# Denominators of five late sets taken straight from the probabilities in the last group of an attention kernel

### What does this kernel compute?

```python
scores = jnp.einsum('bhqd,bhkd->bhqk', q, k) / math.sqrt(HEAD_DIM)
scores = jnp.where(causal[None, None, :, :], scores, jnp.float32(-1e+20))
attn = jax.nn.softmax(scores, axis=-1)
out = jnp.einsum('bhqk,bhkd->bhqd', attn, v)
```

### Which lines change?

In the last group, sets 12, 14, 16, 18 and 19 of the 20 are no longer summed by GpSimd. TensorE multiplies ones with both halves of each of their steps directly, right behind that step's product with the values, so the accumulation in PSUM holds the same terms. GpSimd skips these sets; the count of finished sums and the choice of the slot of `sums` go by the number of sums made (`sums_made`), and ScalarE, before it overwrites a slot of `probs`, waits for the sum only where there is one.

```diff
+DIRECT = [len(SETS) - k for k in (8, 6, 4, 2, 1)]
+
+
+def unsummed(g, j):
+
+    return g == GROUPS - 1 and j in DIRECT
+
+
+def sums_made(g, j):
+
+    return g * len(SETS) + sum(not unsummed(g, k) for k in range(j + 1))
...
             def set_sum(g, j):
 
-                q = g * len(SETS) + j
+                q = sums_made(g, j) - 1
...
                 if q >= SUM_SLOTS:
-                    g_old, j_old = divmod(q - SUM_SLOTS, len(SETS))
-                    pool.wait_ge(batch_done, g_old * NS + SETS[j_old][-1] + 1)
+                    pool.wait_ge(batch_done, last_use[q - SUM_SLOTS] + 1)
...
-            for g in range(GROUPS):
-                for j in range(len(SETS)):
-                    set_sum(g, j)
+            summed = [(g, j) for g in range(GROUPS) for j in range(len(SETS)) if not unsummed(g, j)]
+            last_use = [g * NS + SETS[j][-1] for g, j in summed]
+            for g, j in summed:
+                set_sum(g, j)
...
-                    act.wait_ge(sum_done, g_old * len(SETS) + SET_OF[s_old] + 1)
+                    if not unsummed(g_old, SET_OF[s_old]):
+                        act.wait_ge(sum_done, sums_made(g_old, SET_OF[s_old]))
...
+            def straight(g, s):
+
+                c, i = STEPS[s]
+                n = g * NS + s
+                for k in range(2):
+                    lo = P if i == c and k == 1 else 0
+                    for h in range(GROUP):
+                        mm = nc.tensor.matmul(od_ps[h * HD:(h + 1) * HD, 1, lo:QW], ones[:],
+                                              probs[:, n % SLOTS, k, h, lo:QW], start=False, stop=s in LAST_OF and k == 1)
+                return mm
+
             def products(g, s):
                 mm = values(g, s)
-                if s == SETS[SET_OF[s]][-1]:
+                if unsummed(g, SET_OF[s]):
+                    mm = straight(g, s)
+                elif s == SETS[SET_OF[s]][-1]:
                     mm = denominators(g, s)
                 mm.then_inc(batch_done, 1)
```

### Where does the old version spend its time?

How to read it: one execution, slowest core, us unless ns; L and a number is a source line. 1 busy time by engine, 2 the same in 40 slices (tenths; PEclk the granted TensorE clock), 3 DMA queues, 4 the chain that set the end, 5 groups by cost and what they waited for, 6 DMA issues and landing times. The chain is left out here.

```text
span 3590.5 us, 62180 instructions
## 1 busy us (share of the span) xinstructions
PE 3407.1 (95%) x25088; PEld 2360.7 (66%) x25088; DVE 2269.7 (63%) x3912; ACT 1413.4 (39%) x1660; POOL 2236.0 (62%) x1029
## 2 busy tenths in 40 slices
PE   1999999899999999999999999999996699999999
PEld 1778888656666666666666666666663388888887
DVE  3577776677777677777767777776770444444443
ACT  2222232145555555555555555555554210011110
POOL 4443220068989998998999899899887022222222
PEclk8999999789999999999999999999998699999999
DMA  9999873412122112212212221221111533334432
GB/s 234 246 249 233 234 208 115 121 35 50 38 62 53 41 48 58 51 38 62 53 41 49 58 51 37 63 54 40 49 31 52 181 72 92 93 93 93 93 93 65
DMA packets 245886, 325.90 MB, mean 91 GB/s; under 512 B 64090, under 2 KB 153818, under 8 KB 245634
## 3 DMA queue, kind: packets, MB, share of 16 engines
q1 hardware_dynamic: 227202, 255.29, 26.5%
q0 software_dynamic: 18432, 67.12, 8.8%
HBM read 223.74 MB, written 97.52 MB: 89 GB/s over the span
## 5 line engine op out<-in xcount | busy, mean ns | idle before, releaser
L742 DVE TENSOR_REDUCE mpart<-mx_ps 128x1 f32<-128x512 f32 (+3 forms) x2560 | 1432.7, 605 | 519.3 <-PE mx_ps L795 338.5
L711 ACT ACTIVATE probs<-st_ps 128x1024 f32<-128x1024 f32 (+1 forms) x1152 | 1063.8, 974 | 852.3 <-PE st_ps L826 621.1
L792 PE MATMUL mx_ps<-k_max,qs 96*128 96x512 f32 (+3 forms) x2560 | 908.5, 416 | 19.9 <-POOL masks L660 17.0
L826 PE MATMUL st_ps<-qs,k_score 98*128 98x512 f32 (+1 forms) x2304 | 723.2, 408 | 0.2
L685 POOL TENSOR_TENSOR sums<-probs 128x1024 f32<-128x1024 f32 x256 | 609.5, 2381 | 161.4 <-ACT probs L711 161.3
L792 PEld LDWEIGHTS mx_ps<-k_max,qs 96*128 96x128 f32 x2560 | 467.7, 195 | 297.1 <-DVE mpart L742 188.9
L687 POOL TENSOR_TENSOR sums<-sums,probs 128x1024 f32<-128x1024 f32 x256 | 608.8, 2378 | 25.5 <-ACT probs L711 6.9
L844 PE MATMUL od_ps<-probs,vs 128*32 128x256 f32 (+1 forms) x9216 | 592.1, 375 | 0.0
L693 POOL TENSOR_TENSOR sums<-sums,probs 128x1024 f32<-128x1024 f32 (+1 forms) x256 | 538.7, 2104 | 20.4 <-ACT probs L711 0.4
L826 PEld LDWEIGHTS st_ps<-qs,k_score 98*128 98x128 f32 x2304 | 421.3, 194 | 72.5 <-ACT probs L711 11.9
L1058 POOL TENSOR_TENSOR h<-h,bb 128x1024 f32<-128x1024 f32 x32 | 105.1, 3283 | 542.8 <-DVE xn_c L1156 542.8
(11 more groups left out here) (104 smaller groups left out, 4006.2 us busy)
## 6 DMA issues: line engine op xcount, KB each, us to landing
qs<-q_hi_scratch SPq DMA_DIRECT2D x128, 256.0 KB, 4.6
h_scratch<-hbuf SPq DMA_DIRECT2D x32, 512.0 KB, 8.4
q_hi_scratch<-rot_hi SPq DMA_DIRECT2D x64, 256.0 KB, 3.5
q_lo_scratch<-rot_lo SPq DMA_DIRECT2D x64, 256.0 KB, 4.2
qs<-q_lo_scratch SPq DMA_DIRECT2D x64, 256.0 KB, 5.7
o_scratch<-od_sb SPq DMA_DIRECT2D x128, 128.0 KB
o_in<-o_scratch SPq DMA_DIRECT2D x32, 512.0 KB, 4.5
o_in<-recip_scratch SPq DMA_DIRECT2D x128, 128.0 KB, 7.7
```

The lines of the kernel that those rows point to most:

```text
L711: nc.scalar.activation(probs[:, n % SLOTS, half, :, lo:QW], st_ps[:, half, :, lo:QW], ACT.Exp, scale=float(HD) ** -0.5).then_inc(exp_done, 1)
L742: nc.vector.tensor_reduce(mpart[:, h * TPC + t, kc:kc + 1], mx_ps[:, e % MAX_BANKS, 0:w], AX, ALU.max).then_inc(max_done, 1)
L792: mm = nc.tensor.matmul(out, qs[c][0:K_ROWS, h, t * P:(t + 1) * P], k_max[0:K_ROWS, kc * CT:kc * CT + w], start=True, stop=not diagonal)
L826: mm = nc.tensor.matmul(out[:, :, lo:QW], k_score[0:M_ROW + 2, kt * P:(kt + 1) * P], qs[c // 2][0:M_ROW + 2, h:h + 2, at + lo:at + QW], st ...
```

### What were the times without the change?

| | |
|---|---|
| time, median of 3 (lowest to highest) | 3591.53 us (3586.33 to 3592.12) |
| profiled execution: time, span | 3592.34 us, 3590.5 us |
| busy PE / DVE / ACT / POOL, share of the span | 95% / 63% / 39% / 62% |
| mean granted TensorE clock | 0.973 |
| first POOL addition of a set (L685), L687, L693, mean | 2381, 2378, 2104 ns |
| last denominators of the attention part start | 2763.67 us |

### What did the forecast say?

GpSimd's additions were taken to bound the end of the attention part: 51.7 us, less 13.3 us of waits, less 2.8 us of clock, plus 4.5 us of products, gives 40.1 us, a gain of 11.5 us; forecast 3580 us, range 3574 to 3586.

### What happened to the run time?

New time over old: 0.9969, so close to no change.

| | before | after |
|---|---|---|
| time, median of seven (lowest to highest) | 3591.53 us (3586.33 to 3594.78) | 3580.04 us (3576.05 to 3586.24) |
| ratio after to before, 95% interval | | 0.9969, 0.996 to 0.9979 |
| profiled execution: time, span | 3592.34 us, 3590.5 us | 3586.24 us, 3584.4 us |
| busy PE / POOL | 3407.1 us / 2236.0 us | 3411.8 us / 2205.4 us |
| mean granted TensorE clock | 0.973 | 0.974 |

The account below looks back on a forecast made before the run.

Parts of the forecast that it names:

- TensorE waits for sums: Last 50 us of the attention part: TensorE's six waits for GpSimd's sums, 13.3 us, expected to vanish almost entirely.
- Added products: TensorE, same stretch: straight products instead of sums cost 4.5 us more for four pairs; the single diagonal step costs nothing.
- The clock: Behind 2754 us: mean granted clock 0.55 after TensorE idled; a busy TensorE should save some 2.8 us.
- The sum: From denominators at 2713.08 us to the end of those beginning at 2763.67: 51.7 us becomes 40.1, gain 11.5.
- The rest of the kernel: The last part, behind a barrier, should move as a whole; no separate size given.
- The other side: Attention end: TensorE sets the pace, old waits return, only 4.5 us of products stay: 3596 us; chance of slower 0.02.

### Why the predicted time was right, and which terms were off

The prediction was 3580 us; measured were 3580.04 us. The main cause of the 11.5 us: in the last 50 us of the attention part GpSimd's additions set the pace, and TensorE stood still for their results. A set is two steps, whose four halves GpSimd adds up in 7.2 us before TensorE multiplies the sum with ones; the change took 28.5 us of these additions away (13 of them, by the rows of the kernel before). With GpSimd still making every sum and TensorE issuing exactly what it does after the change, 7.2 of the 11.0 us that the stretch had gained were gone (the last part began 58.2 us behind the products with the sum of set 10, against 62.0 us before and 51.0 us after), and the kernel took 3588.63 us. The other 3.8 us come from TensorE no longer having to wait for the results of the last sums.

- **TensorE waits for sums.** The prediction read 13.3 us of waits from the kernel before and expected nearly none to be left. None was left on sums 13, 15 and 17. The term was somewhat too small: a wait is counted from the modelled end of the matmuls before it, 1.07 us after they begin, while in the kernel after the denominators begin 0.89 us behind the values. That is 0.18 us more for each of six waits, 1.1 us in all, which the change did not take away.
- **Added products.** Expected were 0.86 us for each straight step and 4.5 us in all, the single diagonal step for nothing. Measured are starts 0.86 us apart for straight products as for products with the values (2752.77, 2753.63 and 2754.50 us), thus 1.72 us for a pair of full steps against some 0.55 to 0.57 us for its sum. By the starts of the rows, with the waits and the clock taken out, the pair of set 14 cost 1.3 us, the pairs of sets 18 and 19 1.2 us each and that of set 16 only 0.7 us: one of its steps is a diagonal one, which the prediction counted as full, and from the scores behind that step to the next values it was 1.15 us instead of 1.51. That is 4.4 us; the single diagonal step of set 12 cost 0.2 us (0.76 against 0.55 us at the upper clock). With the straight products of six of these steps left out, one of them diagonal, the stretch fell by 4.6 us at the upper clock, so these products lie on the path.
- **The clock.** Expected was to win back 2.8 us that the kernel before lost at a mean clock of 0.55 behind 2754 us. That stretch did run at the upper level after the change, but the loss in it had been 2.4 us: 32 passes with the values took 3.64 us against 1.93 at the upper level, not 1.72, and the two sets in front of and behind them lost 0.29 us (0.86 against 0.57 us from start to start) and 0.44 us (1.08 against 0.64 us). Not foreseen was that the clock would lie low at the front of the stretch for longer than before, 6.8 us instead of 3.4: it cost 2.9 us after, against some 1.5 us before (the same work took 4.25 us at the upper level). Before, from the denominators of set 11 to the values of step 22 took 5.60 us, 4.05 without the fall (4.25 less the 0.2 us that the diagonal step now costs more).
- **The sum.** The prediction had 40.1 us from the denominators of set 11 to the end of the last ones. Less 1.1 us for the waits, plus 1.4 us for the clock in front, 0.4 us for the clock behind and 0.1 us for the added products makes 40.9 us; measured are 40.7 us (2714.86 to 2755.55 us). The single terms were off by up to 1.4 us and cancelled for the most part.
- **The rest of the kernel.** The last part began earlier by as much as the attention part ended earlier, as expected: its first load came 3.1 us behind the last copy in both. That the medians fit to a tenth of a microsecond is luck, since single executions lie 10 us apart.
- **The other side.** TensorE does set the pace now, as the way to a slower kernel had it, but at 40.7 us and not at the old pace of GpSimd; the old waits did not come back under other names. Taking the other three sets straight as well put 3.43 us on the same stretch.

Two statements of the Trainium skill bear on this. GPSIMD Engine Reference, section "Performance versus the Vector engine", gives a two-input float32 addition of 2,048 elements per partition 4497 ns on GpSimd and 2293 ns on VectorE. The traces agree in the ratio, 1.95 here against 1.96: 1,024 elements took 2.38 us on GpSimd and, in the last part, 1.22 us on VectorE, which has nothing to do while these sums are made. Whether VectorE should take them instead, no run here tried. TensorE: Matmul & The Clock Gate, Part 1, says that the chip watches activity in a free-running window, so that the number of matmuls at the lower clock at the start of one kernel differs from run to run. The traces fit it, though this is the middle of a kernel, and they are of five kernels with one execution each: behind the same wait of 2.14 to 2.15 us the clock lay low for 6.8 us in two of them, for 3.4 us in two, and not at all in one.

### What carries over to other kernels?

Where a pipeline runs out, look again at who sets the pace: a sum on GpSimd saves TensorE some 1.2 us a set, which can pay while TensorE is full (no run here tried it for the sets before 11), and was wrong in the last steps, where TensorE stood still for longer than the product that was saved. Move only as much as fills the gaps, and alternate, so that the helper's remaining work runs behind the steps that no longer need it: five of eight sets gave 11.0 us, all eight gave up 3.4 us of that, and starting one set earlier gave 4.1 us more in its trace, 2.9 of them by the clock. Work that nobody reads still holds the barrier at the end of the part, here for 1.1 us.

### What did the runs show of the hardware?

- The granted clock fell or did not fall behind TensorE waits of the same length. The kernel before has waits of 2.14, 2.16 and 2.14 us for sums, ending at 2713.08, 2735.98 and 2749.33 us. Behind the first one the clock was at 0.50 for 3.4 us, behind the other two it was 1.00 throughout (mean from 2734 to 2754 us). What decides is open: with the sum of set 11 taken straight there was no such wait and no fall, but one run with the wait had no fall either. The windows of the kernel before:

```profile
2714.00:2716.00 2.00, 2.00 (x12) 0.86 (x14) 0.00 (x0) 1.94 (x3) 2.00 (x2) 0.57 0.19 67
2716.00:2718.00 2.00, 2.00 (x30) 1.49 (x23) 0.00 (x0) 0.37 (x1) 1.92 (x2) 0.58 0.00 1
2718.00:2720.00 2.00, 2.00 (x21) 0.98 (x20) 0.00 (x0) 1.68 (x2) 1.92 (x2) 1.00 0.00 0
...
2734.00:2754.00 20.00, 13.66 (x140) 6.29 (x140) 0.00 (x0) 10.43 (x12) 19.61 (x9) 1.00 0.02 8
```

The third of these waits, by the timeline:

```profile
2749.33 0.64 PE L861 MATMUL od_ps<-sums,ones 128*32 128x256 f32 x8 [2.14 <-POOL sums L693]
```

- Such a fall costs little while TensorE waits for somebody else, and its full amount where TensorE is the bottleneck. In the kernel before it took 1.5 us from TensorE, which then stood idle for 1.74 us for the sum of set 14 all the same; in the kernel after it cost 2.9 us. A comparison of two profiled executions within 3 us has to be made between stretches at the same clock; the run with all eight sets straight looked 2.9 us too good until its halves were compared apart.
